# Integer return rows, a row buffer for each expert, and a re-split of weight and scaling work in a fused attention and expert layer

**Profiler page.** How to read it: one execution, slowest core, us unless ns; L and a number is a source line. 1 busy time by engine, 2 the same in 40 slices (tenths; PEclk the granted TensorE clock), 3 DMA queues, 4 the chain that set the end, 5 groups by cost and what they waited for, 6 DMA issues and landing times.

```text
span 284.3 us, 5090 instructions
## 1 busy us (share of the span) xinstructions
PE 176.8 (62%) x1680; PEld 137.4 (48%) x1680; DVE 203.4 (72%) x649; ACT 127.6 (45%) x261; POOL 150.9 (53%) x203
## 2 busy tenths in 40 slices
PE   1348969779795796979665522003399999991000
PEld 1024637457563574757454411003299999980000
DVE  1336498998999989998989864843966777771382
ACT  3225665836465363746333201930146666550034
POOL 8036343633274752578345676889901453347382
PEclk9999577955559575555955555555569999996555
DMA  6368499857002590001000010113001111001744
GB/s 178 123 194 222 149 271 335 259 144 247 0 25 80 132 306 21 3 9 30 11 30 20 19 53 25 39 36 95 0 1 29 52 56 55 24 23 42 213 108 126
DMA packets 30249, 26.90 MB, mean 95 GB/s; under 512 B 2704, under 2 KB 26512, under 8 KB 30096
## 3 DMA queue, kind: packets, MB, share of 16 engines
q1 hardware_dynamic: 26160, 22.09, 26.5%
q0 software_dynamic: 1792, 3.44, 3.7%
q10 hardware_dynamic: 2272, 1.05, 1.3%
HBM read 16.84 MB, written 11.06 MB: 98 GB/s over the span
## 4 chain that ended last, share of the span: by engine, by line
DVE 32%; issue 21%; POOL 18%; PE 10%; DMA 8%; ACT 4%; SPq 3%; ACTq 1%; POOLq 0%; DVEq 0%
POOL returned L548 8%; POOL dispatched L500 7%; DVE oc L755 5%; DVE nmax L836 3%; DVE ret L900 3%; DVE vx_lo L729 2%; SPq L363 2%; DVE qx L736 2%; DMA y<-returned 2%; DVE x2a L877 2%; DVE qk_lo L722 1%; DMA qk_bias<-w_proj 1%; PE s_bank L969 1%; PE s_bank L975 1%; PE t_bank L995 1%
## 5 line engine op out<-in xcount | busy, mean ns | idle before, releaser
L320 POOL TENSOR_TENSOR p_lo<-p,p_hi 128x512 f16<-128x512 f32 x21 | 24.3, 1160 | 30.8 <-ACT p_hi L622 26.5
L548 POOL DMA_INDIRECT returned<-ye,ret x24 | 22.6, 940 | 34.1 <-DVE ye L909 28.9
L621 ACT ACTIVATE p<-t_bank 128x512 f32<-128x512 f32 x32 | 19.0, 592 | 38.3 <-PE t_bank L995 38.2
L755 DVE TENSOR_TENSOR oc<-o_bank,rden 32x64 f32<-32x64 f32 x128 | 28.0, 219 | 1.6
L990 PE MATMUL t_bank<-mT,aux 96*128 96x128 bf16 x128 | 18.2, 291 | 14.3 <-DVE mT L833 14.3
L836 DVE TENSOR_REDUCE nmax<-s_bank 128x8 f32<-128x512 f32 x32 | 21.8, 685 | 5.5 <-PE s_bank L975 5.0
L665 ACT ACTIVATE gate<-s_bank 128x320 f32<-128x320 f32 x32 | 14.0, 437 | 23.2 <-PE t_bank L1129 23.2
L919 DVE TENSOR_TENSOR h<-gate,t_bank 128x320 f32<-128x320 f32 x32 | 15.4, 483 | 12.6 <-ACT gate L665 12.6
L465 POOL TENSOR_SCALAR qx<-q,f32c 96x512 f16<-96x512 f16 x24 | 16.8, 707 | 12.7 <-DMA q<-qk_parts 12.5
L969 PE MATMUL s_bank<-half 32*128 32x512 bf16 x32 | 16.8, 525 | 9.7 <-DMA k<-qk_parts 7.6
L1012 PE MATMUL o_bank<-vx_hi,p_hi 128*128 128x66 f16 x128 | 21.5, 232 | 1.4 <-DVE p_lo L320 1.1
(11 more groups left out here) (153 smaller groups left out, 607.8 us busy)
## 6 DMA issues: line engine op xcount, KB each, us to landing
w_raw<-W SPq DMA_DIRECT2D x24, 256.0 KB, 5.3
qk_parts<-qk_hi SPq DMA_DIRECT2D x8, 256.0 KB, 2.2
returned<-zero SPq DMA_DIRECT2D x1, 2048.0 KB, 13.8
y<-returned SPq DMA_DIRECT2D x8, 256.0 KB, 4.5
q<-qk_parts SPq DMA_DIRECT2D x12, 128.0 KB, 2.8
k<-qk_parts SPq DMA_DIRECT2D x12, 128.0 KB, 2.9
dispatched<-c_disp SPq DMA_DIRECT2D x1, 1300.0 KB, 7.7
xe<-dispatched SPq DMA_DIRECT2D x8, 130.0 KB, 2.2
```

The lines of the kernel that those rows point to most:

```text
L320: engine.tensor_tensor(p_lo[:, n % 2, :], p32[:, n % 2, :], p_hi[:, n % 2, :], ALU.subtract).then_inc(p_lo_done[n % 2], 1)
L548: gp.indirect_dma_start(back, bass.IndirectOffsetOnAxis(ap=ret[0:n, e % 4, j:j + 1], axis=0), ye[0:n, e % 2, j, :], None).then_inc(returne ...
L755: ins = ve.tensor_tensor(oc[lanes, u % 2, first:second + 1:second - first], num, rden[lanes, n % 2].unsqueeze(3).to_broadcast([QB, 2, NG, ...
```

**Timings so far.**

| what | value |
|---|---|
| time, median of 3 (lowest, highest) | 287.31 us (287.05, 288.36) |
| the profiled execution: its time, its span | 286.11 us, 284.3 us |
| TensorE clock granted, mean of the span | 0.69 of full |
| busy: PE, VectorE (DVE), ScalarE (ACT), GpSimd (POOL) | 62%, 72%, 45%, 53% |

**Computes.**

```python
def _L0_attn_ref(x, Wq, bq, Wk, bk, Wv, bv, Wo, bo):      # 16 heads of 8, window of 16 to each side
    ...
    scores = jnp.where(band[None, None, :, :], scores, -jnp.inf)
    attn = jax.nn.softmax(scores, axis=-1)
    out = jnp.einsum('bhqk,bkhd->bqhd', attn, v).reshape(B, S, Hs)
    return out @ Wo + bo
def _L0_ffn_ref(x, Wg, bg, W1, W2, W3):                   # E = 8 experts, top 2, H = 512
    ...
    capacity = int(T / E * CAP_F)                         # 320 rows for each expert
    gate_logits = xt @ Wg + bg
    top_v, top_i = jax.lax.top_k(gate_logits, TOPK)
    seq = jnp.cumsum(expert_label, axis=0) * expert_label # the rank of a token in its expert
    valid = (seq > 0) & (seq <= capacity)
    ...
    h = jax.nn.silu(jnp.einsum('ecd,edh->ech', disp, W1)) * jnp.einsum('ecd,edh->ech', disp, W2)
    out = jnp.einsum('ech,ehd->ecd', h, W3)
    ...
    y = (routing_w[:, :, None] * sel).sum(axis=1)
x = _layernorm(x + _L0_attn_ref(...), axis=-1)
x = _layernorm(x + _L0_ffn_ref(...), axis=-1)
```

**Change tried.** The return row of a token is now written as an integer into the row's last column, so that the scatter reads its indices from `xe` itself; `ret` and its two VectorE casts per expert go. `xe` has a buffer for each of the 8 experts instead of 4 that are used in turn, so the loads wait only for the sends. All lower weight parts are made by VectorE, 20 ahead of the first expert and 4 among its chunks; GpSimd makes none. ScalarE makes 16 instead of 8 of the high parts inside the attention. The normalised rows `x2a` are scaled by ScalarE, one step later, from a `shift` that VectorE computes. The ranks of the fourth group run one step later.

```diff
--- before.py
+++ after.py
@@ -57,8 +57,8 @@
 LOW_P_GP = [n for n in range(SPU * (NU - 1)) if n % SPU != 3]
 
 HEADS = [{"ve": [0], "act": [2], "gp": [1, 3]}, {"ve": [0], "act": [1, 2], "gp": [3]}]
-SPLIT_ACT = 8
-SPLIT_VE = 12
+SPLIT_ACT = 16
+SPLIT_AHEAD = 20
 SM_ROW, SM_REV, SM_TOK, SM_DUMP, SM_FLAT, SM = 0, 4, 12, 28, 60, 92
 LAG = 3
 BIG = -1.0e30
@@ -110,7 +110,7 @@
         f[:, P + SM_FLAT + k * NT:P + SM_FLAT + (k + 1) * NT] = E * CAP + k * T + token + 1
     c["c_f32"] = f
     d = np.zeros((E * CAP, ROW), np.float32)
-    d[:, D + 1] = 2 * T + np.arange(E * CAP)
+    d[:, D + 1] = (2 * T + np.arange(E * CAP)).astype(np.int32).view(np.float32)
     c["c_disp"] = d
     return c
 
@@ -153,6 +153,7 @@
         vareps = sb("vareps", [P, 4], F32)
         rstd = sb("rstd", [P, 4], F32)
         mhalf = sb("mhalf", [P, 4], F32)
+        shift = sb("shift", [P, 2, 2], F32)
 
 
         actx = ExitStack()
@@ -210,7 +211,7 @@
 
 
         ectx = ExitStack()
-        xe = sb("xe", [P, 4, 3, ROW], F32, ectx)
+        xe = sb("xe", [P, E, 3, ROW], F32, ectx)
         xeT_hi = sb("xeT_hi", [P, 2, CAP], F32R, ectx)
         xeT_lo = sb("xeT_lo", [P, 2, CAP], F32R, ectx)
         gate = sb("gate", [P, 2, CAP], F32, ectx)
@@ -219,7 +220,6 @@
         h_lo = sb("h_lo", [P, 4, CAP], F32R, ectx)
         yT = sb("yT", [P, 2, CAP], F32, ectx)
         ye = sb("ye", [P, 2, 3, D], F32, ectx)
-        ret = sb("ret", [P, 4, 3], I32, ectx)
         y01 = sb("y01", [P, B, 2, TR, D], F32, ectx)
         z = sb("z", [P, B, TR, D], F32, ectx)
         zo = sb("zo", [P, B, TR, D], F32, ectx)
@@ -276,16 +276,16 @@
         o_filled, oc_done, at_done = map(sem, ("o_filled", "oc_done", "at_done"))
         at_hi_done, at_lo_done = sem("at_hi_done"), sem("at_lo_done")
         bo_added = sem("bo_added")
-        var_done, rstd_done, x2_done, x2b_done = map(sem, ("var_done", "rstd_done", "x2_done", "x2b_done"))
+        var_done, rstd_done, shift_done, x2_done, x2b_done = map(sem, ("var_done", "rstd_done", "shift_done", "x2_done", "x2b_done"))
         gap_done, egap_done, label_done = map(sem, ("gap_done", "egap_done", "label_done"))
         slot_done, index_done, rows_done, return_rows = map(sem, ("slot_done", "index_done", "rows_done", "return_rows"))
         sent = [sem(f"sent{i}") for i in range(len(GROUPS))]
         w_in = [sem(f"w_in{n}") for n in range(3 * E)]
-        w_hi_done, w_split_gp, w_split_ve = map(sem, ("w_hi_done", "w_split_gp", "w_split_ve"))
-        xe_in = [sem(f"xe_in{i}") for i in range(4)]
+        w_hi_done, w_split = sem("w_hi_done"), sem("w_split")
+        xe_in = [sem(f"xe_in{e}") for e in range(E)]
         xeT_filled, xeT_hi_done, xeT_split = map(sem, ("xeT_filled", "xeT_hi_done", "xeT_split"))
         ab_filled, gate_done, h_done, h_hi_done, h_split = map(sem, ("ab_filled", "gate_done", "h_done", "h_hi_done", "h_split"))
-        w3_done, yT_done, yb_filled, ye_done, ret_done = map(sem, ("w3_done", "yT_done", "yb_filled", "ye_done", "ret_done"))
+        w3_done, yT_done, yb_filled, ye_done = map(sem, ("w3_done", "yT_done", "yb_filled", "ye_done"))
         returned = [sem("returned_even"), sem("returned_odd")]
         y0_in, y1_in = [sem(f"y0_in{b}") for b in range(B)], [sem(f"y1_in{b}") for b in range(B)]
         y_sum, fin_var, fin_shift, fin_rstd, fin_done = map(sem, ("y_sum", "fin_var", "fin_shift", "fin_rstd", "fin_done"))
@@ -398,12 +398,9 @@
                 if e == 0:
                     for i, (_, n) in enumerate(GROUPS):
                         sp.wait_ge(sent[i], 16 * 2 * n)
-                if e >= 4:
-                    sp.wait_ge(ye_done, 3 * (e - 3))
-                    sp.wait_ge(ret_done, 2 * (e - 3))
                 filled = disp[e * CAP:(e + 1) * CAP, :]
-                sp.dma_start(xe[:, e % 4, 0:2, :], filled[0:256, :].rearrange("(j p) d -> p j d", p=P)).then_inc(xe_in[e % 4], 16)
-                sp.dma_start(xe[0:64, e % 4, 2, :], filled[256:CAP, :]).then_inc(xe_in[e % 4], 16)
+                sp.dma_start(xe[:, e, 0:2, :], filled[0:256, :].rearrange("(j p) d -> p j d", p=P)).then_inc(xe_in[e], 16)
+                sp.dma_start(xe[0:64, e, 2, :], filled[256:CAP, :]).then_inc(xe_in[e], 16)
             for i in range(2):
                 sp.wait_ge(returned[i], 48 * E // 2)
             for b in range(B):
@@ -439,16 +436,9 @@
                 gp.tensor_scalar(mT[64:96, i, :], half[64:96, 2 * P:3 * P], 1.0, 0.0, ALU.mult, ALU.add).then_inc(mT_rows, 1)
             gp.wait_ge(mT_rows, 2)
 
-            gp.tensor_scalar(x2a[:, :, D + 1], small[:, SM_TOK:SM_TOK + NT], 1.0, 0.0, ALU.mult, ALU.add).then_inc(return_rows, 1)
-            gp.tensor_scalar(x2b[:, :, D + 1], small[:, SM_TOK:SM_TOK + NT], float(T), 1.0, ALU.add,
+            gp.tensor_scalar(x2a[:, :, D + 1].bitcast(I32), small[:, SM_TOK:SM_TOK + NT], 1.0, 0.0, ALU.mult, ALU.add).then_inc(return_rows, 1)
+            gp.tensor_scalar(x2b[:, :, D + 1].bitcast(I32), small[:, SM_TOK:SM_TOK + NT], float(T), 1.0, ALU.add,
                              ALU.mult).then_inc(return_rows, 1)
-
-            def w_split_third(n):
-                e, part = divmod(n, 3)
-                cols = slice(part * H, (part + 1) * H)
-                gp.wait_ge(w_hi_done, n + 1)
-                gp.tensor_tensor(w_lo[:, e, cols], w_raw[:, e, cols], w_hi[:, e, cols].bitcast(F32),
-                                 ALU.subtract).then_inc(w_split_gp, 1)
 
             steps = [1]
 
@@ -536,17 +526,12 @@
                     send(*rows_of)
                 to_send = to_send[now:]
 
-            for n in range(SPLIT_VE, 3 * E):
-                w_split_third(n)
-
-
             for e in range(E):
                 gp.wait_ge(ye_done, 3 * (e + 1))
-                gp.wait_ge(ret_done, 2 * (e + 1))
                 for j in range(3):
                     n = P if j < 2 else 64
                     gp.indirect_dma_start(
-                        back, bass.IndirectOffsetOnAxis(ap=ret[0:n, e % 4, j:j + 1], axis=0),
+                        back, bass.IndirectOffsetOnAxis(ap=xe[0:n, e, j, D + 1:D + 2].bitcast(I32), axis=0),
                         ye[0:n, e % 2, j, :], None).then_inc(returned[e % 2], 16)
             for b in range(B + 2):
                 if b < B:
@@ -622,6 +607,12 @@
                     act.activation(p_hi[:, n % 2, :], t_bank[n % 2][:, :], ACT.Exp, scale=SCALE).then_inc(p_hi_done, 1)
                 if s >= LAG_O + SPU and s % SPU == LAG_O % SPU and s <= LAG_O + SPU * NU:
                     merged_high((s - LAG_O) // SPU - 1)
+                for what, i in after_step(s - 2):
+                    if what == "WO":
+                        act.wait_ge(shift_done, i + 1)
+                        for t in range(2):
+                            act.activation(x2a[:, 2 * i + t, 0:D], res[:, t, :], ACT.Identity, bias=shift[:, i % 2, t:t + 1],
+                                           scale=rstd[:, t:t + 1]).then_inc(x2_done, 1)
                 for what, i in after_step(s - 1):
                     if what in ("xT", "q", "k", "V"):
                         prepare(what, i)
@@ -630,8 +621,8 @@
                         first, n = GROUPS[i]
                         act.wait_ge(x2_done, first + n)
                         act.activation(x2b[:, first:first + n, 0:D], x2a[:, first:first + n, 0:D], ACT.Copy).then_inc(x2b_done, 1)
-                if split_in(s) is not None:
-                    w_high(split_in(s))
+                for n in split_in(s):
+                    w_high(n)
                 if s < SPU * (NU - 1) and s % SPU >= 2:
                     expand(s // SPU + 1, s % SPU - 2)
                 for what, i in after_step(s - 2):
@@ -847,6 +838,8 @@
                     if what in ("xT", "q", "k", "V"):
                         prepare(what, i)
                     if what == "WO":
+                        if i >= 1:
+                            ve.wait_ge(x2_done, 2 * i)
                         ve.wait_ge(spare_filled, count(what, i))
                         ve.wait_ge(bo_added, i // 2 + 1)
                         ve.tensor_tensor(res[:], mb((what, i))[:, 0:UT].rearrange("p (t d) -> p t d", t=2),
@@ -873,32 +866,29 @@
                     if what == "WO":
 
                         ve.wait_ge(rstd_done, i + 1)
-                        for t in range(2):
-                            ve.tensor_scalar(x2a[:, 2 * i + t, 0:D], res[:, t, :], mv[:, t, 0:1], rstd[:, t:t + 1],
-                                             ALU.subtract, ALU.mult).then_inc(x2_done, 1)
+                        ve.scalar_tensor_tensor(out=shift[:, i % 2], in0=mv[:, 0:2, 0], scalar=-1.0, in1=rstd[:, 0:2],
+                                                op0=ALU.mult, op1=ALU.mult).then_inc(shift_done, 1)
                     if what == "LG":
                         route(i)
                     if what == "RK":
                         place(i)
 
-            for n in range(SPLIT_VE):
+            def w_low(n):
 
                 e, part = divmod(n, 3)
```

(29 more changed lines are left out.)

**After the run.** About level: a run takes 0.36% more time than it did.

The changed kernel took 288.89 us (median of 20 runs, 287.73 to 290.39) beside 288.13 us for the old one in the same runs: a ratio of 1.0036, 95% interval 1.002 to 1.0051. It is slower by about a third of a per cent; 278.8 us had been forecast, in a range that ended at 283.0. The profiled execution has a span of 286.8 us, 2.5 us more than the old one's. The medians differ by 0.8 us only: the old kernel's profiled execution (286.11 us) was faster than its median, so what is read from the two traces overstates the loss by some 1.7 us.

What follows compares the result with a forecast made beforehand. Bounds: the attention's end, paced by GpSimd's row sends and VectorE, and an 8.86 us VectorE cast starting the expert stage. Gains of 5.8 and 2.5 us, with about 1 us won and lost on GpSimd, sum to 8.3: 278.8 us, range 273.5 to 283.0.

Steps and rivals of the forecast that it cites:

- Weight work moved from GpSimd to VectorE frees the start of the expert stage: Expert-stage start: without the 8.86 us cast, first products come about 8.9 us earlier, less 3.1 us, leaving 5.8 us.
- TensorE's climb to the higher of its two clocks: Start of the expert stage: low clock at first, 0.81 over 206 to 218, about 4.6 us; climb moved forward, not removed.
- Scaling rows on ScalarE wins 2.5 us in the attention: Attention: VectorE saves 0.44 us per unit, 3.5 us over eight; 2.5 counted because ScalarE's hand-over costs latency at the tail.
- The longer VectorE run slows GpSimd's last sends by about 1 us: End of the attention: VectorE's longer subtraction run slows the last sends by about what the later ranks spare, 1 us.
- The counter-entry: Attention: the later fourth-group ranks spare GpSimd about 1 us of waiting, set against the slower last sends.
- the sum: Whole kernel: forecast gain of 8.3 us, from 5.8 at the expert stage and 2.5 in the attention; ranks and sends about cancel.
- the sentence on the other side: ScalarE's added work delays exponentials 1.4 us per unit, sends lose 3 us, low clock eats expert gain: 291 us; slower 0.03.
- the 3 us for the sends: End of the attention, slower case: the longer VectorE run holds up GpSimd's last sends by 3 us.

**Why the prediction was wrong.**

The main cause of the measured outcome: ScalarE stood 10.4 us in the second attention unit for a weight part that had not been loaded. The change has ScalarE copy two high weight parts in each unit of 256 tokens instead of one, so the parts with numbers 2 and 3 are asked for at about 39 us instead of at 54 us and later. Their loads come behind two fills of tables in device memory (1,300 KB and 2,048 KB) in SyncE's queue: the issue of part 2 begins at 36.5 us and stands 9.75 us by itself, that of part 3 follows at 46.3 us, and the copies start only at 49.8 us. ScalarE issues in order, so the exponentials behind the copies wait, then the subtractions on VectorE and GpSimd, then TensorE. Three runs show it from three sides: the changed kernel with one part per unit took 279.9 us (the old kernel 287.3); the old kernel with two parts per unit and nothing else took 297.1 us; the changed kernel with the two fills issued behind these two loads took 279.7 us. What the other parts of the change won is 7.4 us (287.3 less 279.9). What the wait cost is 9.7 us in the old kernel and, in the changed one, 8.2 us (0.8 above the old kernel with it, 7.4 below without it, each beside its own runs of the old kernel). The difference of 8.2 and 7.4 is the small loss that was measured.

Point by point:

- Weight work moved from GpSimd to VectorE frees the start of the expert stage, worth 5.8 us: right, a little too high. From the first expert's transposes to the end the kernel takes 83.7 us instead of 89.1, 5.4 us less. Moving only that work, with the casts kept, took the old kernel from 287.3 to 283.2 us, and the first cast fell from 8.86 to 0.16 us. The 5.8 us were the cast's 8.9 less 3.1 for two chunks of products at full pace; in the changed kernel the first two chunks take 4.4 us (205.2 to 209.6), at a granted clock of 0.50. The forecast that TensorE's climb to the higher of its two clocks would be moved and not removed agrees: in the old kernel the first product of the stage begins at 197.2 us, the granted clock is 0.50 until 206 us, 0.62 over the next 6 us and 1.00 from 212 us on; in the changed kernel the first product begins only at 205.2 us, and the clock is 0.61 from 206 to 212 us and 1.00 after that. With one part per unit the first product begins at 195.9 us, and the clock is 0.50 until 202 us, 0.88 over the next 2 us and 1.00 after that: the climb comes some 8 us earlier than in the old kernel.
- Scaling rows on ScalarE wins 2.5 us in the attention: right in kind, too high in size. Put back on VectorE in the kernel with one part per unit, it cost 1.1 us by the ratios and 1.8 us by the medians (281.7 beside 279.9 us), with intervals that overlap, and 2.0 us beside the kernel with two parts per unit and the fills behind the loads, measured in the same session. The changed kernel's lag behind the old one, 9.4 us where the first unit's heads are merged, shrinks by 0.35 us per unit to 7.0 at the last, not far from the forecast 0.44 us of VectorE time per unit; in the old kernel with two parts per unit and the scalings still on VectorE it does not shrink.
- The longer VectorE run slows GpSimd's last sends by about 1 us: right. The last four take 5.6 us instead of 4.5. The counter-entry, about 1 us from the fourth group's later ranks, has no run of its own: GpSimd's 0.95 us wait for those ranks is gone from the trace, but its worth in time wasn't tried.
- The step that failed: the sum priced ScalarE's second weight part per unit at nothing, and the sentence on the other side at its own work, "some 1.4 us in each of eight units" together with the scalings (with the 3 us for the sends that makes 14.2 us, more than its 291 us would need). Both asked how long the copies take and whether ScalarE has room. The copies cost nothing measurable: with 16 parts in the attention, each behind its load, the kernel took 279.5 us, with 8 parts 279.9. The question left out was whether the input would be there. It could have been read from the old trace: its queue issues parts 2 to 8 from 36.4 us on behind the same two fills, taking 13.3 us for them, and ScalarE copies its second part at 39.2 us. The old kernel asked for part 2 only at 53.8 us, so the late loads cost it nothing and no wait in its profile pointed at them.

The other terms add up to nearly what was measured: 8.3 us were forecast (which from 287.3 gives 279.0 us, not quite the 278.8 that was written), and without the wait 7.4 us were measured. Of these, the move of the weight work had 4.2 us when tried alone, and the scalings 1.1 to 2.0; for the 1.2 to 2.1 us that remain no run stands.

The Trainium skill, "DMA: Bandwidth & Descriptors", section "Queues, rings and completion order", states that on each DMA engine descriptors are consumed in ring order. By that rule a load behind 3.3 MB of fills waits for them. The trace agrees in the outcome (13.3 us from the start of the issue to landing for part 2, against a median of 5.2 us among the weight loads before 80 us), and so does the run with the fills behind the loads. But 9.75 of the 13.3 us passed in the issue itself, of which that rule says nothing; why the issue stood is not shown.

**What to carry to other kernels.**

Moving work earlier in an in-order engine moves the time at which its inputs must be there: look up when each input lands (issue order in its queue, what is ahead of it, time to landing) before pricing the work itself, since the old profile shows no wait for a load whose reader came late. An engine at 45% busy has room for work, not for a wait, and a wait at the start of a pipelined stage can come out whole at its end (here 10.5 us of wait made the old kernel 9.7 us longer). When a change of many parts moves nothing, look for one part that takes back what the others gave, and undo that part alone.

**What the runs showed of the hardware.**

The first weight load behind fills of 1,300 KB and 2,048 KB held SyncE's issue queue for 9.75 us, where the median issue of a weight load took 0.43 us; with two loads moved ahead of the fills, the first load behind them held it for 12.45 us. So the fills delayed here not only the load right behind them but every later issue of SyncE as well.

A VectorE cast of 128x2 elements, 0.16 us with GpSimd idle, stood 8.86 us while GpSimd ran the last seven of its 12 subtractions (1.25 us each) and part of one before them, back to back, and ended when the last of them did; it did not get in between two of them. In the other direction GpSimd's small operations beside VectorE's subtractions of 0.61 us went only from about 0.20 to 0.52 us each, and its sends from 0.95 to as much as 1.50 us. The Trainium skill, "SBUF — State Buffer", section "SBUF: two separate sides", states that the port pair that the two engines share (VectorE needs it for some of its operations) goes to whichever starts first for its whole instruction, while the other fully blocks; the trace agrees that the cast blocks, but shows it blocked over a run of instructions and not over one. That the pair is what the cast waited for is an inference; what the runs show is the cast with GpSimd busy and with GpSimd idle.
